# Two-layer graph kernel: degree and scaled rows per row block, y turned in half steps, new engine orders

## The chip, the cores and the metric

One Trainium2 chip with eight cores. Each core works on one element of the batch of eight, with no exchange between them. The time is the device time of the slowest core, in microseconds; a result is the median over several runs. The profile is one execution, taken on its slowest core. PE is TensorE, DVE is VectorE, ACT is ScalarE, POOL is GpSimd, SP is SyncE.

## What is computed

Per core: x has 2048 rows of 64, adj is a 2048 x 2048 matrix, U is 2048 x 16. In short form:

```python
# layer one
Ws = 0.5 * (adj + adj.T)
K = Ws * sigmoid(U @ U.T)
d = rsqrt(maximum(K.sum(-1), 1e-12))
y = w_scale * (K * d[:, None] * d[None, :]) @ x
x = layernorm(x + y)
# layer two
A = adj + eye
x = layernorm(x + (A @ x) / A.sum(-1))
```

K is symmetric, so only its upper half is made from adj, block by block, and the lower half is turned (transposed) on PE.

## The kernel before

Rows are cut into 16 blocks of 128 (`m`), columns into 4 chunks of 512 (`c`). Blocks are taken in nine groups: block 0, block 1, then pairs (2,3), (4,5) up to (14,15) (L20). For each block and each chunk at or right of the diagonal there is a strip: 40 in all, numbered in `STRIPS` (L134). Strips 8 to 15 belong to blocks 2 and 3, 16 to 21 to blocks 4 and 5, 36 and 37 to blocks 12 and 13, 38 and 39 to blocks 14 and 15.

The matrix is loaded by SyncE alone, tile after tile, in a fixed order (L939). SyncE's queue then waits once, for the products that still read the place of x's second copy, and loads that copy, `x_res`, there (L954, L955); after it come only the stores of the output.

Layer one in steps, each named in the order lists:
- `strip s` on PE turns the four (or fewer) blocks of adj below the diagonal into a bank (L542); `strip s` on DVE adds the straight blocks to it (L760).
- `gate s` on PE multiplies U's parts (L551), and on ACT takes the sigmoid (L651).
- `k s` on DVE multiplies both and 0.5, and sums the row into `row_parts` (L772).
- `turn g.h` and `own g` on PE turn finished blocks of K of group g for the rows of group h (L577, L570), and ACT copies them and sums their rows (L672, L662).
- `degree` on DVE sums a group's `row_parts` (L784). `z` on POOL takes the maximum with a small number, the power -0.5, and scales the group's rows of x by it (L887, L889, L894).
- `prod m.pair` on PE multiplies the scaled rows of block m with K's row, for a pair of chunks, into `acc` (L559). 32 of them; each increments `product_done` by one when it ends.
- `y pair` on PE turns y, which ACT has copied from `acc` in two halves (L588, L680).
- `center n` and `scale n` on DVE are the first layernorm, for two blocks at a time, with the power between them on POOL (L802 to L820, L908). `center 0` waits also for `x_res` (L798).

Layer two's products are `layer m.n` on PE (L601), which wait for the normalised x of block m; n is one of four pieces of the output. Then follow `out`, `norm`, `second` and `last` for each piece.

What sets the order: every engine works through its list (`PE_ORDER`, `ACT_ORDER`, `DVE_ORDER`, `POOL_ORDER`) strictly in turn, and waits on counting semaphores whose values are worked out from places in these lists. Six banks of PSUM are used in turn, in PE's order, by strip, gate, turn and own; a step waits until the bank's user six places before is done (L506). A product's number is its place among the products in PE's order:

```python
PRODUCT_NO = {u[1]: n for n, u in enumerate(u for u in PE_STEPS if u[0] == "prod")}
...
    return 1 + max(PRODUCT_NO[(m, p)] for m in blocks for p in pairs)
...
            sp.wait_ge(product_done, products_of(range(2 * G, 3 * G), [1]))
            sp.dma_start(x_res, x).then_inc(xres_in, 16)
```

## Time and profile before

| | us |
|---|---|
| median of 3 runs | 119.1 |
| lowest, highest | 118.58, 119.5 |
| span of the profiled execution, slowest core | 117.4 |
| spans of the eight cores | 115.7 to 117.4 |

| engine | busy us | share |
|---|---|---|
| PE | 104.4 | 89% |
| DVE | 81.8 | 70% |
| ACT | 51.6 | 44% |
| POOL | 30.3 | 26% |

The span runs from the first to the last instruction of the core; the device time has a little around it. A PE that reads as busy isn't at its peak, since the ends of its pipelined matmuls are modelled. A share over the whole span says little by itself: the loads fill the first 64 us, layer one's products reach to 81 us, and layer two takes the rest.

### The profile page before, as it was taken

To read this page: it belongs to the slowest core of one execution; us is meant where nothing else is said; L and a number is where in the kernel's file an instruction comes from. 1 tells how busy PE (TensorE), PEld (TensorE's weight loads), DVE (VectorE), ACT (ScalarE), POOL (GpSimd) and SP (SyncE) were. 2 spreads that over 40 slices of the span, in tenths; PEclk is the share of its full clock that TensorE was granted. 3 is DMA by queue.
4 is the path that set the end of the run, shared out by engine and by line. 5 is a ranking of instruction groups with operands and counts; after the bars stand their busy time and mean duration, and the time that the engine had idled before them with its cause. 6 is when DMAs were issued, how large, how long until landed. Compare 5 with 4: busy or idle time off the path is not lost.

```text
span 117.4 us, 2383 instructions; the slowest of 8 cores (115.7 to 117.4 us)
## 1 busy us (share of the span) xinstructions
PE 104.4 (89%) x790; PEld 64.2 (55%) x790; DVE 81.8 (70%) x298; ACT 51.6 (44%) x212; POOL 30.3 (26%) x62
## 2 busy tenths in 40 slices
PE   5938679989699999999999999999999999999910
PEld 4825464454454769545474743333566666689700
DVE  1699999949777499885866862127999002989871
ACT  5455595897666579238579674022000002010000
POOL 2000023240025005106037457103544100053121
PEclk9999999999999999999999999999999999999995
DMA  2799899999999999999982001400000000000301
GB/s 61 200 242 270 257 317 346 345 335 288 305 349 308 315 336 334 316 330 329 338 311 92 0 0 27 155 6 0 0 0 3 6 0 0 0 0 6 134 0 45
DMA packets 8220, 19.68 MB, mean 168 GB/s; under 512 B 1040, under 2 KB 2320, under 8 KB 8208
## 3 DMA queue, kind: packets, MB, share of 16 engines
q1 hardware_dynamic: 8064, 19.47, 53.0%
q8 instruction: 6, 0.10, 0.3%
q10 hardware_dynamic: 144, 0.07, 0.2%
q14 instruction: 6, 0.05, 0.1%
HBM read 19.01 MB, written 0.52 MB: 166 GB/s over the span
## 4 chain that ended last, share of the span: by engine, by line
PE 61%; DMA 12%; SPq 12%; DVE 6%; issue 4%; POOL 2%; POOLq 1%; DVEq 0%
PE acc L559 22%; PE acc L601 18%; DMA v_sb<-in_v 12%; SPq L942 11%; PE banks L577 9%; PE banks L542 7%; PE banks L551 2%; POOL rstd L914 2%; PE banks L588 1%; PE banks L611 1%; PE banks L570 1%; DVE k_sb L847 1%; PE banks L601 1%; DVE k_sb L772 1%; POOLq L319 1%
## 5 line engine op out<-in xcount | busy, mean ns | idle before, releaser
L559 PE MATMUL acc<-k_sb,z_sb 128*64 128x512 f32 x128 | 30.6, 603 | 0.0
L760 DVE TENSOR_TENSOR banks<-v_sb,banks 128x512 f32<-128x512 f32 (+3 forms) x36 | 20.8, 603 | 9.5 <-PE banks L542 9.3
L672 ACT ACTIVATE k_sb<-banks 128x256 f32<-128x256 f32 (+1 forms) x71 | 23.2, 355 | 8.1 <-PE banks L577 8.0
L651 ACT ACTIVATE k_sb<-banks 128x512 f32<-128x512 f32 (+3 forms) x36 | 17.9, 535 | 9.6 <-PE banks L551 8.4
L772 DVE SCALAR_TENSOR_TENSOR k_sb<-banks,k_sb 128x512 f32<-128x512 f32 (+3 forms) x36 | 20.9, 598 | 0.8 <-ACT k_sb L651 0.3
L601 PE MATMUL acc<-v_sb,u_both 128*64 128x256 f32 (+1 forms) x184 | 21.3, 389 | 0.0
L542 PE MATMUL banks<-ident,v_sb 128*128 128x128 f32 x120 | 17.9, 275 | 2.0 <-DVE k_sb L772 1.1
L601 PEld LDWEIGHTS acc<-v_sb,u_both 128*64 128x64 f32 x184 | 13.0, 137 | 7.6 <-issue 0.9
L542 PEld LDWEIGHTS banks<-ident,v_sb 128*128 128x128 f32 x120 | 13.7, 140 | 5.9 <-issue 3.0
L577 PE MATMUL banks<-ident,k_sb 128*128 128x128 f32 x113 | 16.4, 274 | 0.0
L672 ACT ACTIVATION_READ_ACCUMULATOR k_sb<-banks 128x1 f32 x71 | 15.7, 223 | 0.0
L559 PEld LDWEIGHTS acc<-k_sb,z_sb 128*64 128x64 f32 x128 | 7.9, 136 | 13.6 <-issue 11.6
L577 PEld LDWEIGHTS banks<-ident,k_sb 128*128 128x128 f32 x113 | 13.1, 141 | 2.3 <-issue 1.6
L551 PE MATMUL banks<-u_both 128*128 128x512 bf16 (+3 forms) x40 | 12.3, 350 | 2.2 <-DVE k_sb L772 1.2
L900 POOL TENSOR_TENSOR v_sb<-v_sb,ident 128x128 f32<-128x128 f32 x16 | 8.1, 513 | 20.1 <-DVE banks L760 20.1
L685 ACT ACTIVATE k_sb<-acc 128x512 f32<-128x512 f32 (+1 forms) x2 | 1.0, 490 | 21.0 <-PE acc L601 21.0
L887 POOL TENSOR_SCALAR d_sb<-deg 128x2 f32<-128x2 f32 (+1 forms) x9 | 2.0, 219 | 30.8 <-DVE deg L784 30.8
L914 POOL TENSOR_TENSOR rstd<-var,minus_half 128x2 f32<-128x2 f32 (+2 forms) x4 | 4.5, 1130 | 19.2 <-DVE var L852 19.2
L908 POOL TENSOR_TENSOR rstd<-var,minus_half 128x2 f32<-128x2 f32 x8 | 5.6, 697 | 11.9 <-DVE var L811 11.9
L551 PEld LDWEIGHTS banks<-u_both 128*128 128x128 bf16 x40 | 3.6, 98 | 8.9 <-DVE k_sb L772 3.9
L601 PE MATMUL banks<-v_sb,u_both 128*64 128x128 f32 x128 | 7.6, 274 | 0.0
L601 PEld LDWEIGHTS banks<-v_sb,u_both 128*64 128x64 f32 x128 | 7.0, 137 | 0.4 <-issue 0.2
(61 smaller groups left out, 94.4 us busy)
## 6 DMA issues: line engine op xcount, KB each, us to landing
v_sb<-in_v SPq DMA_DIRECT2D x21, 512.0 KB, 16.7
v_sb<-in_v SPq DMA_DIRECT2D x20, 256.0 KB, 7.6
k_sb<-in_w SPq DMA_DIRECT2D x2, 512.0 KB, 18.1
k_sb<-in_x SPq DMA_DIRECT2D x1, 512.0 KB, 3.3
v_sb<-in_v SPq DMA_DIRECT2D x2, 128.0 KB, 6.4
z_sb<-in_x SPq DMA_DIRECT2D x2, 128.0 KB, 10.9
z_sb<-in_x SPq DMA_DIRECT2D x1, 256.0 KB, 17.9
out_x<-k_sb SPq DMA_DIRECT2D x1, 256.0 KB, 2.0
```

The lines of the kernel that those rows point to most:

```text
L542: t = pe.transpose(bank[:, q * P:(q + 1) * P], v_block(strip_first(m, c) + q, m), ident[:, :])
L551: pe.matmul(bank_of("gate", (s,))[:, 0:width], u_stat[:, m * P:(m + 1) * P], u_move[:, first * P:first * P + width], start=True, stop=True ...
L559: mm = pe.matmul(acc[C * h:C * (h + 1), pair, :], z_sb[:, place(m), :], k_row(m, 2 * pair + h), start=(m == 0), stop=True, skip_group_chec ...
L577: t = pe.transpose(bank[:, at:at + P], block_of_k(r, q), ident[:, :])
L601: mm = pe.matmul(y2_bank[n][C * h:C * (h + 1), at:at + (end - q) * P], z1[:, place(m), 0:C], v_two(m, q + h * G, end + h * G), start=(m == ...
L651: act.activation(strip(m, c), bank, ACT.Sigmoid).then_inc(gate_ready, 1)
L672: act.activation(dst, src, ACT.Copy, accum_out=row_parts[:, place(q), turned_slot(g):turned_slot(g) + 1]).then_inc(kt_kept, 1)
L760: v.tensor_tensor(out, rows, other, ALU.add).then_inc(s_ready, 1)
L772: v.scalar_tensor_tensor(out=dst, in0=both, scalar=0.5, in1=factor, op0=ALU.mult, op1=ALU.mult, accum_out=row_parts[:, place(m), slot:slot ...
L900: g.tensor_tensor(block, block, ident[:, :], ALU.add).then_inc(diag_added, 1)
L914: g.tensor_tensor(of_piece(rstd, piece), of_piece(var, piece), of_piece(minus_half, piece), ALU.pow).then_inc(rstd2_ready, 1)
L942: sp.dma_start(dst, src).then_inc(tile_in[t], 16)
```

## The change

Degree and z now go by block, 16 of each: `dve_degree` reduces one row of `row_parts` once that block's own last strip is in, and `pool_z` does its three operations on one block. `LAST_STRIP` and `turned_for` go by block too; the first block of a pair needs no `own` copy. A product of block m waits for z of block m. `pe_y_turned` and `act_y` take the half as an argument, so that each half of y is a step of its own in the lists. All four order lists are new in layer one; the PE list is the same from `layer2.0` on. The waits of SyncE are as before. In the diff the two orders of ACT are left out.

```diff
@@ -134,7 +134,7 @@
 STRIPS = [(m, c) for g in range(NGR) for c in range(quad_group(g), NC_) for m in blocks_of(g)]
 NS = len(STRIPS)
 STRIP_NO = {s: n for n, s in enumerate(STRIPS)}
-LAST_STRIP = [max(n for n, (m, c) in enumerate(STRIPS) if group_of(m) == g) for g in range(NGR)]
+LAST_STRIP = [max(n for n, (r, c) in enumerate(STRIPS) if r == m) for m in range(NB)]
 
 
 def strip_first(m, c):
@@ -190,18 +190,18 @@
 
 
 PE_ORDER = """
-    move0 stat0 move3 move1 gate0 move2 strip0 strip1 gate1 gate2 gate3 stat1 strip2 gate4 gate5 gate6 gate7
-    strip3 gate8 gate9 gate10 strip4 turn0.2 gate11 stat2 strip5 stat3 gate12 turn0.1 strip6 gate13 prod0.0
-    gate14 strip7 gate15 strip8 gate16 turn0.4 gate17 prod0.1 strip9 turn0.5 gate18 gate19 turn0.7 gate20
-    strip10 strip11 turn1.2 prod1.1 gate21 turn1.8 strip12 gate22 gate23 gate24 strip13 gate25 gate26 turn0.8
-    strip14 strip15 own2 prod1.0 gate27 turn1.5 turn1.6 turn1.7 gate28 turn1.4 turn0.3 strip16 strip17 turn0.6
-    prod3.0 prod2.0 prod3.1 strip18 turn2.4 turn3.4 strip19 turn2.3 turn1.3 gate29 strip20 strip21 prod2.1 own3
-    turn2.8 turn2.7 strip22 turn2.5 strip23 turn2.6 strip24 own4 strip25 prod4.1 prod5.1 strip26 turn3.8 strip27
-    prod5.0 prod4.0 turn3.7 turn3.6 turn3.5 strip28 strip29 gate30 prod6.1 prod7.1 turn4.7 turn4.5 gate31
-    prod6.0 prod7.0 own5 gate32 turn4.6 gate33 strip32 strip33 turn4.8 turn5.6 turn5.7 own6 gate34 gate35 gate36
-    prod8.1 prod9.0 prod9.1 gate37 strip36 turn5.8 turn6.8 strip37 strip38 turn6.7 gate38 own7 prod11.1 prod11.0
-    gate39 turn7.8 strip39 own8 prod10.1 prod13.0 prod12.0 prod10.0 prod15.0 prod14.0 prod8.0 prod13.1 y0
-    prod15.1 prod14.1 prod12.1 layer0.0 layer1.0 y1 layer2.0 layer3.0 layer0.1 layer1.1 layer4.0 layer5.0
+    move0 stat0 move3 move1 gate0 move2 strip0 gate1 gate2 gate3 strip1 gate4 gate5 gate6 strip2 gate7 turn0.2
+    strip3 gate8 gate9 strip4 stat1 gate10 gate11 stat2 strip5 gate12 turn1.2 gate13 gate14 strip6 prod0.1
+    turn0.1 gate15 gate16 stat3 strip7 turn0.7 gate17 strip8 gate18 prod0.0 gate19 strip9 turn0.8 strip10
+    turn0.6 gate20 gate21 strip11 prod1.1 gate22 turn0.4 strip12 turn0.3 turn0.5 prod1.0 turn1.6 gate23 turn1.7
+    strip13 turn1.8 gate24 own2 strip14 gate25 turn1.4 turn1.5 gate26 strip15 gate27 turn1.3 gate28 strip16
+    strip17 prod2.1 prod2.0 prod3.0 strip18 strip19 own3 prod3.1 turn2.8 strip20 turn2.3 gate29 turn2.4 strip21
+    turn2.7 turn3.4 turn2.6 turn2.5 strip22 strip23 strip24 prod4.1 prod4.0 prod5.1 strip25 strip26 own4 turn3.5
+    turn3.8 strip27 turn3.7 prod5.0 turn3.6 strip28 strip29 gate30 prod6.1 prod6.0 prod7.1 own5 turn4.5 turn5.6
+    gate31 prod7.0 gate32 gate33 strip32 turn4.6 turn4.7 turn4.8 strip33 turn5.7 gate34 turn5.8 gate35 prod8.1
+    prod9.1 prod9.0 prod8.0 gate36 own6 gate37 strip36 strip37 turn6.7 turn6.8 strip38 gate38 prod10.0 prod11.0
+    own7 turn7.8 strip39 gate39 own8 prod11.1 prod12.1 prod12.0 prod13.0 prod14.0 prod15.0 prod13.1 y0.0 y0.1
+    prod10.1 prod15.1 prod14.1 layer0.0 y1.0 y1.1 layer1.0 layer2.0 layer3.0 layer0.1 layer1.1 layer4.0 layer5.0
     layer2.1 layer6.0 layer7.0 layer8.0 layer9.0 layer10.0 layer11.0 layer12.0 layer13.0 layer14.0 layer15.0
     layer3.1 layer4.1 layer5.1 out0 layer6.1 layer7.1 layer8.1 layer9.1 layer10.1 layer11.1 layer12.1 layer13.1
     layer14.1 layer15.1 layer0.2 layer1.2 layer2.2 layer3.2 out1 layer4.2 layer5.2 layer6.2 layer7.2 layer8.2
@@ -210,28 +210,29 @@
     layer15.3 out3
 """
 ACT_ORDER = """
 ...
 """
 DVE_ORDER = """
-    move0 stat0 move3 move1 move2 strip0 strip1 k0 k1 stat1 strip2 k2 strip3 k3 strip4 degree0 k4 stat2 strip5
-    stat3 k5 strip6 k6 strip7 strip8 k7 k8 degree1 strip9 k9 strip10 strip11 k10 k11 strip12 k12 strip13 k13
-    strip14 strip15 k14 k15 degree2 strip16 strip17 k16 k17 strip18 k18 strip19 k19 strip20 strip21 k20 k21
-    degree3 strip22 k22 strip23 k23 strip24 strip25 k24 k25 strip26 k26 strip27 k27 degree4 strip28 strip29 k28
-    k29 strip30 strip31 k30 k31 degree5 strip32 strip33 k32 k33 strip34 strip35 k34 k35 degree6 strip36 k36
-    strip37 strip38 k37 k38 degree7 strip39 k39 degree8 center0 scale0 center1 center2 scale1 center3 scale2
-    center4 scale3 center5 scale4 center6 scale5 center7 scale6 scale7 norm0 norm1 last0 last1 norm2 norm3 last2
-    last3
+    move0 stat0 move3 move1 move2 strip0 k0 strip1 k1 strip2 k2 strip3 k3 strip4 degree0 k4 stat1 stat2 strip5
+    k5 strip6 k6 stat3 strip7 strip8 k7 degree1 k8 strip9 k9 strip10 k10 strip11 k11 strip12 k12 strip13 k13
+    strip14 k14 degree2 strip15 k15 degree3 strip16 strip17 k16 k17 strip18 strip19 k18 k19 strip20 k20 strip21
+    degree4 k21 strip22 degree5 strip23 k22 strip24 k23 k24 strip25 k25 strip26 k26 degree6 strip27 k27 degree7
+    strip28 k28 strip29 k29 strip30 k30 strip31 degree8 k31 strip32 k32 degree9 strip33 k33 strip34 k34 strip35
+    degree10 k35 degree11 strip36 k36 strip37 degree12 strip38 k37 k38 degree13 strip39 degree14 k39 degree15
+    center0 scale0 center1 scale1 center2 center3 scale2 center4 scale3 center5 scale4 scale5 center6 center7
+    scale6 scale7 norm0 norm1 last0 last1 norm2 norm3 last2 last3
 """
 POOL_ORDER = """
-    diagonal0 diagonal1 z0 diagonal2 z1 diagonal3 z2 diagonal4 diagonal5 z3 diagonal6 diagonal7 z4 diagonal8
-    diagonal9 z5 diagonal10 diagonal11 z6 diagonal12 diagonal13 diagonal14 z7 diagonal15 z8 ones0 first0 first1
-    first2 first3 first4 first5 first6 first7 second0 second1 second2 second3
+    diagonal0 z0 diagonal1 z1 z2 diagonal2 z3 diagonal3 diagonal4 diagonal5 z4 z5 z6 diagonal6 z7 diagonal7
+    diagonal8 z8 diagonal9 z9 z10 z11 diagonal10 z12 diagonal11 z13 z14 ones0 z15 diagonal12 diagonal13
+    diagonal14 first0 diagonal15 first1 first2 first3 first4 first5 first6 first7 second0 second1 second2
+    second3
 """
 
 def steps(order):
@@ -257,9 +258,11 @@
 COPIES_BEFORE = [sum(copies_of(u) for u in TURNS[:n]) for n in range(len(TURNS) + 1)]
 
 
-def turned_for(g):
-
-    return max([COPIES_BEFORE[TURN_NO[u] + 1] for u in TURNS if u == ("own", (g,)) or u[0] == "turn" and u[1][1] == g], default=0)
+def turned_for(m):
+
+    g = group_of(m)
+    return max([COPIES_BEFORE[TURN_NO[u] + 1] for u in TURNS
+                if u == ("own", (g,)) and m > GROUPS[g][0] or u[0] == "turn" and u[1][1] == g], default=0)
 
 
 
@@ -480,10 +483,6 @@
         def of_chunk(ap, c, q0=0, q1=G):
             return by_chunk(ap)[:, c // 2, c % 2, q0:q1]
 
-        def of_group(ap, g):
-            q = GROUPS[g][0] % G
-            return of_chunk(ap, quad_group(g), q, q + size_of(g))
-
         def spread(ap):
             return ap.unsqueeze(2).to_broadcast([P, ap.shape[1], C])
 
@@ -552,9 +551,8 @@
                       start=True, stop=True).then_inc(logit_ready, 1)
 
         def pe_product(pe, m, pair):
-            g = group_of(m)
-            pe_wait(pe, z_ready, g + 1)
-            pe_wait(pe, kt_kept, turned_for(g))
+            pe_wait(pe, z_ready, m + 1)
+            pe_wait(pe, kt_kept, turned_for(m))
             for h in range(2):
                 mm = pe.matmul(acc[C * h:C * (h + 1), pair, :], z_sb[:, place(m), :], k_row(m, 2 * pair + h),
                                start=(m == 0), stop=True, skip_group_check=True, tile_position=(0, C * h))
@@ -578,15 +576,14 @@
                     at += P
             t.then_inc(kt_ready, 1)
 
-        def pe_y_turned(pe, pair):
+        def pe_y_turned(pe, pair, half):
 
             pe_wait(pe, k_ready, NS)
             pe_wait(pe, kt_kept, COPIES_BEFORE[-1])
-            for half in range(2):
-                pe_wait(pe, y_out, 2 * pair + half + 1)
-                for q in range(2 * half, 2 * half + 2):
-                    t = pe.transpose(yn_bank[half][:, pair, q * P:(q + 1) * P], y_sb[:, pair, q * P:(q + 1) * P], ident[:, :])
-                t.then_inc(yn_ready, 1)
+            pe_wait(pe, y_out, 2 * pair + half + 1)
+            for q in range(2 * half, 2 * half + 2):
+                t = pe.transpose(yn_bank[half][:, pair, q * P:(q + 1) * P], y_sb[:, pair, q * P:(q + 1) * P], ident[:, :])
+            t.then_inc(yn_ready, 1)
 
         def pe_layer2(pe, m, n):
             pair, q0, q1 = PIECES[n]
@@ -672,12 +669,11 @@
                 act.activation(dst, src, ACT.Copy,
                                accum_out=row_parts[:, place(q), turned_slot(g):turned_slot(g) + 1]).then_inc(kt_kept, 1)
 
-        def act_y(act, pair):
+        def act_y(act, pair, half):
 
             act.wait_ge(product_done, max(products_of(range(NB), [pair]), products_of(range(NB // 2), range(PAIRS))))
-            for half in range(2):
-                at = slice(half * CW // 2, (half + 1) * CW // 2)
-                act.activation(y_sb[:, pair, at], acc[:, pair, at], ACT.Copy).then_inc(y_out, 1)
+            at = slice(half * CW // 2, (half + 1) * CW // 2)
+            act.activation(y_sb[:, pair, at], acc[:, pair, at], ACT.Copy).then_inc(y_out, 1)
 
         def act_y2(act, n):
             pair, q0, q1 = PIECES[n]
@@ -778,10 +774,11 @@
             dst = (u_stat if part == "stat" else u_move)[:, k * CW:(k + 1) * CW]
             v.tensor_copy(dst, bank_of(part, (k,))).then_inc(split_kept, 1)
 
-        def dve_degree(v, g):
-            v.wait_ge(k_ready, LAST_STRIP[g] + 1)
-            v.wait_ge(kt_kept, turned_for(g))
-            v.tensor_reduce(of_group(deg, g), of_group(row_parts, g), AX.X, ALU.add).then_inc(deg_ready, 1)
+        def dve_degree(v, m):
+            v.wait_ge(k_ready, LAST_STRIP[m] + 1)
+            if turned_for(m):
+                v.wait_ge(kt_kept, turned_for(m))
+            v.tensor_reduce(deg[:, place(m):place(m) + 1], row_parts[:, place(m), :], AX.X, ALU.add).then_inc(deg_ready, 1)
 
         def dve_ln1_center(v, n):
 
@@ -792,7 +789,7 @@
             done = n * LN1_STEPS
             if n == 0:
                 v.wait_ge(scale_in, 16)
-                v.wait_ge(z_step, NGR * Z_STEPS)
+                v.wait_ge(z_step, NB * Z_STEPS)
                 v.tensor_scalar(scaled_d[:, :], d_sb[:, :], scale_sb[:, 0:1], None, ALU.mult).then_inc(scaled_ready, 1)
                 v.wait_ge(scaled_ready, 1)
                 v.wait_ge(xres_in, 16)
@@ -880,18 +877,17 @@
                     dve_ln2_scale(v, *what)
 
 
-        def pool_z(g, n):
-
-            d, rows = of_group(d_sb, n), of_group(z_sb, n)
-            g.wait_ge(deg_ready, n + 1)
-            g.tensor_scalar(d, of_group(deg, n), EPS_DEG, None, ALU.max).then_inc(z_step, 1)
-            g.wait_ge(z_step, n * Z_STEPS + 1)
-            g.tensor_tensor(d, d, of_group(minus_half, n), ALU.pow).then_inc(z_step, 1)
-            for k, (first, end) in enumerate(X_PARTS):
-                if any(first <= place(m) < end for m in blocks_of(n)):
-                    g.wait_ge(x_in[k], 16)
-            g.wait_ge(z_step, n * Z_STEPS + 2)
-            g.tensor_tensor(rows, rows, spread(d), ALU.mult).then_inc(z_ready, 1)
+        def pool_z(g, m):
+
+            at = place(m)
+            d = d_sb[:, at:at + 1]
+            g.wait_ge(deg_ready, m + 1)
+            g.tensor_scalar(d, deg[:, at:at + 1], EPS_DEG, None, ALU.max).then_inc(z_step, 1)
+            g.wait_ge(z_step, m * Z_STEPS + 1)
+            g.tensor_tensor(d, d, minus_half[:, at:at + 1], ALU.pow).then_inc(z_step, 1)
+            g.wait_ge(x_in[next(k for k, (first, end) in enumerate(X_PARTS) if first <= at < end)], 16)
+            g.wait_ge(z_step, m * Z_STEPS + 2)
+            g.tensor_tensor(z_sb[:, at, :], z_sb[:, at, :], d.to_broadcast([P, C]), ALU.mult).then_inc(z_ready, 1)
 
         def pool_diagonal(g, m):
```

## Rows read from the trace of the kernel before

**Rows 1.** Page: busy time of PE, then PE and DMA in 40 equal slices

```profile
PE 104.4 (89%) x790; PEld 64.2 (55%) x790; DVE 81.8 (70%) x298; ACT 51.6 (44%) x212; POOL 30.3 (26%) x62
...
PE   5938679989699999999999999999999999999910
...
DMA  2799899999999999999982001400000000000301
```

**Rows 2.** The chain of waits in order of time: start us, us, what

```profile
70.93 7.02 PE acc L559 x32
77.95 0.59 PE banks L588 x4
78.53 2.73 PE acc L559 x12
81.26 1.72 PE acc L601 x8
...
83.56 14.87 PE acc L601 x136
```

**Rows 3.** Busy time of each engine in three stretches (us from the span's start)

```profile
24.89:30.91 6.02, 5.03 (x32) 3.00 (x32) 5.05 (x11) 5.17 (x22) 0.14 (x1) 1.00 0.99 289
30.91:36.11 5.20, 5.06 (x35) 3.38 (x35) 3.34 (x10) 3.41 (x24) 1.35 (x3) 1.00 1.00 346
36.11:77.88 41.77, 41.77 (x259) 23.18 (x259) 27.44 (x79) 25.07 (x123) 14.15 (x31) 1.00 0.66 217
```

**Rows 4.** DVE's degree line: duration ns min/median/max, first and last start

```profile
L784 DVE TENSOR_REDUCE deg<-row_parts x9: 155/174/176, 16.8 to 72.0; 128x2 f32<-128x20 f32 x7, 128x1 f32<-128x10 f32 x2
```

**Rows 5.** POOL's z, one block and a pair: start us, us, line, operation

```profile
23.29 0.23 POOL L887 TENSOR_SCALAR d_sb<-deg 128x1 f32<-128x1 f32 x1 [0.57 <-DVE deg L784]
...
24.33 0.29 POOL L894 TENSOR_TENSOR z_sb<-z_sb,d_sb 128x64 f32<-128x64 f32 x1
...
34.48 0.23 POOL L887 TENSOR_SCALAR d_sb<-deg 128x2 f32<-128x2 f32 x1 [9.45 <-DVE deg L784]
...
35.65 0.40 POOL L894 TENSOR_TENSOR z_sb<-z_sb,d_sb 128x128 f32<-128x128 f32 x1
```

**Rows 6.** DVE, one strip and its k: start us, us, line, operation

```profile
28.30 0.70 DVE L760 TENSOR_TENSOR banks<-v_sb,banks 128x512 f32<-128x512 f32 x1
29.03 0.69 DVE L772 SCALAR_TENSOR_TENSOR k_sb<-banks,k_sb 128x512 f32<-128x512 f32 x1
...
29.65 0.69 DVE L760 TENSOR_TENSOR banks<-v_sb,banks 128x512 f32<-128x512 f32 x1
```

**Rows 7.** ACT, the second copy of y

```profile
81.31 0.66 ACT L680 ACTIVATE k_sb<-acc 128x256 f32<-128x256 f32 x2 [3.51 <-PE acc L559]
```

**Rows 8.** SyncE's queue around 72 us

```profile
71.98 0.33 SPq L955 DMA_DIRECT2D k_sb<-in_x  x1
```

**Rows 9.** Page, DMA issues: KB each, median us from issue to landing

```profile
k_sb<-in_x SPq DMA_DIRECT2D x1, 512.0 KB, 3.3
```

**Rows 10.** DVE in the first layernorm

```profile
78.47 0.48 DVE L802 SCALAR_TENSOR_TENSOR k_sb<-banks,scaled_d,k_sb 128x64 f32<-128x64 f32 x2 [4.61 <-PE banks L588]
...
80.44 0.29 DVE L820 TENSOR_TENSOR u_both<-k_sb,rstd 128x128 f32<-128x128 f32 x1 [0.62 <-POOL rstd L908]
80.65 0.47 DVE L802 SCALAR_TENSOR_TENSOR k_sb<-banks,scaled_d,k_sb 128x64 f32<-128x64 f32 x2
...
83.17 0.31 DVE L820 TENSOR_TENSOR u_both<-k_sb,rstd 128x128 f32<-128x128 f32 x1
```

**Rows 11.** PE's last matmul

```profile
111.78 0.33 PE L611 MATMUL banks<-ident,k_sb 128*128 128x128 f32 x1 [0.38 <-ACT k_sb L685]
```

**Rows 12.** Stretches behind it: busy time by engine, then PEclk, DMA share, GB/s

```profile
112.20:114.00 1.80, 0.00 (x0) 0.00 (x0) 1.70 (x10) 0.00 (x0) 0.00 (x0) 1.00 0.00 0
114.00:115.00 1.00, 0.00 (x0) 0.00 (x0) 0.61 (x4) 0.00 (x0) 0.69 (x1) 0.53 0.00 0
```

**Rows 13.** PE's warm-up line at launch, by stretch

```profile
1.40:3.00 1.60, 1.57 (x8) 1.32 (x9) 1.00 0.55 115
...
4.80:6.00 1.20, 0.87 (x8) 0.56 (x6) 1.00 0.95 275
```

More of the change, by code:

```diff
@@ L212 @@
 ACT_ORDER = """
-    stack1 gate0 gate1 gate2 gate3 gate4 gate5 gate6 gate7 gate8 gate9 gate10 turn0.2 gate11 gate12 turn0.1
-    gate13 gate14 gate15 gate16 turn0.4 gate17 turn0.5 gate18 gate19 turn0.7 gate20 turn1.2 gate21 turn1.8
-    gate22 gate23 gate24 gate25 gate26 turn0.8 own2 gate27 turn1.5 turn1.6 turn1.7 turn1.4 turn0.3 turn0.6
-    gate28 turn2.4 turn3.4 turn2.3 turn1.3 gate29 own3 turn2.8 turn2.7 turn2.5 turn2.6 own4 turn3.8 turn3.7
-    turn3.6 turn3.5 gate30 turn4.7 turn4.5 gate31 own5 gate32 turn4.6 gate33 turn4.8 turn5.6 turn5.7 own6 gate34
@@ L218 @@
-    gate35 gate36 gate37 turn5.8 turn6.8 turn6.7 gate38 own7 gate39 turn7.8 own8 y0 y1 out0 out1 out2 out3
-    store0
+    stack1 gate0 gate1 gate2 gate3 gate4 gate5 gate6 turn0.2 gate7 gate8 gate9 gate10 gate11 turn1.2 gate12
+    gate13 gate14 turn0.1 gate15 gate16 gate17 turn0.7 gate18 gate19 turn0.8 gate20 gate21 turn0.6 turn0.4
+    gate22 turn0.3 turn0.5 turn1.6 gate23 turn1.7 turn1.8 gate24 own2 gate25 turn1.4 turn1.5 gate26 gate27
+    turn1.3 gate28 own3 turn2.8 turn2.3 turn2.4 gate29 turn2.7 turn3.4 turn2.6 turn2.5 own4 turn3.5 turn3.8
@@ L220 @@
+    gate30 turn3.7 turn3.6 own5 turn4.5 gate31 turn5.6 gate32 gate33 turn4.6 turn4.7 gate34 turn4.8 turn5.7
+    gate35 turn5.8 gate36 own6 gate37 turn6.7 gate38 turn6.8 own7 gate39 turn7.8 own8 y0.0 y0.1 y1.0 y1.1 out0
+    out1 out2 out3 store0
 """
 DVE_ORDER = """
-    move0 stat0 move3 move1 move2 strip0 strip1 k0 k1 stat1 strip2 k2 strip3 k3 strip4 degree0 k4 stat2 strip5
-    stat3 k5 strip6 k6 strip7 strip8 k7 k8 degree1 strip9 k9 strip10 strip11 k10 k11 strip12 k12 strip13 k13
-    strip14 strip15 k14 k15 degree2 strip16 strip17 k16 k17 strip18 k18 strip19 k19 strip20 strip21 k20 k21
```

## The prediction, made before the change was run

> **What bounds the kernel now.** I read the page first, to see which engine has no room [rows 1]: PE is busy 104.4 of 117.4 us, and from the slice at 32 us to the one that ends at 111 us its digit is always 9; the transfers stop near 64 us, so behind that no tile can be late. The chain of waits in order of time [rows 2] then shows what sets the end: from 70.93 to 98 us it is PE alone, products, the turning of y and layer two in one unbroken line. Whatever makes PE idle there is paid in full; whatever fills a hole of PE ahead of it is earned in full. PE busy by stretch [rows 3] shows where the holes are: 6.02 - 5.03 = 1.0 us between 24.89 and 30.91 us, 0.1 us up to 36.11, none from there to 77.88. DVE (27.4 of 41.8 us), ACT (25.1) and POOL (14.2) have room in that last stretch.
>
> A diff of hand-written orders must be read against every wait that it does not edit, because counting semaphores are reached by position. So after the profile I went through the waits on `product_done`, one by one, with the new order of products.
>
> **Part 1, degree and scaled rows per block.** DVE gets 16 reductions of 155 ns in place of seven of 174 and two of 155 [rows 4]: 2.48 - 1.53 = +0.95 us. It lies in DVE's idle time of the last stretch of [rows 3] and costs nothing while that cover lasts. POOL's chain for one block runs from 23.29 to 24.62 us, 1.33 us; for a pair from 34.48 to 36.05, 1.57 us [rows 5]. Seven pairs become fourteen singles: 7 x (2.66 - 1.57) = +7.6 us on POOL, on top of 14.2 busy in 41.8 us. A first block is ready 0.24 us earlier than its pair was, a second about 1.1 us later. The tightest place is the last: after own8 I reckon 1.4 us until degree14 is in, then 2.66 us and the ones' memset, some 4.2 us in all; PE reaches prod15.0 five products later, 5 x 0.88 = 4.4 us (7.02 us for eight [rows 2]). Hidden, by 0.2 us. The Trainium skill (VectorE: DVE Perf Modes, "The TRN2 errata") speaks against such splitting: a small operation pays a fixed latency each time. The rows agree, 155 against 174 ns for half the work; both give the same +0.95 us.
>
> **Part 2, the products pulled ahead.** Ahead of strip14 (whose tile lands at 30.9 us) the new PE order holds four more turns (0.22 us each), prod1.0 (0.88) and own2 (0.11), and two gates fewer (0.44): +1.43 us of work for 1.0 us of holes. So strip14 starts about 0.5 us later, with 1.43 us less behind it. But DVE now alternates strip and k, at 0.72 + 0.62 us each (28.30, 29.03, 29.65 [rows 6]), and the six banks are reused at other places: turn1.4 takes the bank of strip13 and gate27 that of strip14, and I get waits of about 0.5 and 0.2 us there, none before. Followed through, PE starts prod2.1 at about 35.5 us where the old kernel started its next product at 36.1, with 0.2 us more work done: a lead of 0.8. From there both orders hold the same work up to y0. I take a lead of 0.7 us at y0; between 0 (the new waits use it up) and 1.5 us (all holes of [rows 3] filled and the drains with them).
>
> **Part 3, y in half steps.** y0.0 y0.1 and y1.0 y1.1 still stand side by side in both orders, so the split itself does nothing. y1 now has one layer step ahead of it, not two: 0.86 us (1.72 for two [rows 2]), while ACT's two copies take 0.66 us from 81.31 [rows 7]. Covered; nothing.
>
> **Part 4, the term that decides: x's second load.** SyncE waits for the products of blocks 8 to 11, pair 1 (`products_of(range(2 * G, 3 * G), [1])`), because x_res lies over the quad that they read. Before, the last of them in PE's order is prod10.1, the 22nd of 32 products, right behind own8. In the new order prod10.1 is the 30th and stands behind y0.0 y0.1. The diff does not touch this wait. In numbers:
> - Before: prod10.1 starts at 70.93 [rows 2], the load is issued at 71.98 [rows 8], 1.05 us later, and lands 3.3 us after its issue [rows 9], at 75.3. center0 starts at 78.47 [rows 10], when y0 is turned. Slack 3.2 us.
> - After: the first product behind y0 starts at 78.53 - 0.7 = 77.83; issue 78.88; landing 82.2. center0, at the head of DVE with all else behind it, can't start before.
> - From center0's start to x1's first block is 80.44 + 0.29 - 78.47 = 2.26 us [rows 10], the pow on POOL within it. layer0.0 starts at 82.2 + 2.3 = 84.5 us, where the chain of before has 81.26 [rows 2]. +3.2 us. PE, at layer0.0 by 80.56, idles 3.9 us. In general: +3.9 less the lead.
> - Behind it no further stall: scale1, 2.2 us after scale0 (the pair center and scale is 2.18 us when the pow isn't covered), is there at 86.7, and layer0.0, y1 and layer1.0 hold PE until 84.5 + 0.86 + 0.59 + 0.86 = 86.8. Later pairs cost DVE 1.5 us, a center of 1.26 (two from 80.65 to 83.17 [rows 10]) and a scale of 0.21, against 1.72 for two layer steps. PE is again unbroken to the end, so all of it is paid.
>
> **Part 5, the clock.** An idle PE of 3.9 us doesn't occur before. In the tail, PE's last matmul is at 111.78 [rows 11] and the granted clock, 1.00 up to 114, is 0.53 in the stretch behind [rows 12]: it fell about 2 us after PE stopped. So I expect the fall from 2.4 to 1.2 GHz here too. What the lower level costs is seen at launch: the warm-up's matmuls take 1.57 us for eight in the first stretch and 0.87 us for eight after 4.8 us [rows 13], about half speed, and 3.4 us of work lie between 1.4 and 4.8. If as much falls behind the wait, 1.7 us is lost; where the fall comes while PE still idles, part of it is free, about a quarter in the mean. Term: +1.3 us. From below 0 (no fall), from above 3.4 (twice as long low). The Trainium skill (TensorE: Matmul & The Clock Gate, "Part 1: The HAM clock gate") says that recent activity sets the gate, with just two levels and the low one the default. By it the term is paid, without it the sum is 1.3 us less; the tail of the trace agrees.
>
> **Sum.** 117.4 + 3.9 - 0.7 + 1.3 = 121.9 us for the profiled execution. That execution lies 1.7 us under the median of 119.1 (the span runs from first to last instruction), so 123.6 us.
>
> **Rivals.**
> - The late load, but no fall of the clock: 117.4 + 3.2, 122.3 as a median. For it: cores differ in when the fall comes, and the gap is only twice the 2 us. Against it: eight cores, and the slowest counts.
> - The late load, and PE low for twice as long: 1.7 us more than the forecast's full 1.7, near 125.7. It needs PE's share of work behind the wait to be too thin at first; PE is dense there.
> - Not slower: the load is not late, because its wait is met with prod11.1 (the 23rd product) as before, or it lands before center0 asks. Then the lead remains, 119.1 - 0.7 = 118.4. It decides at one point: the issue of x_res must come before about 74.4 us (77.7 less 3.3). Against it: products finish in PE's order and the count is 30.
> - The same without the late load, and with all holes filled: 119.1 - 1.5 = 117.6, faster.
> - The change does what it says only in part 1, and the new waits on banks recur in each stage, as turn1.4's does: 0.2 to 0.5 us each, the lead gone and turned over. With the late load 119.1 + 3.9 + 1.3 = 124.3 and up to 125; inside the range.
>
> **How the numbers follow.** Late load with the clock's fall, lead of 0 to 1.5: 0.68, 122.8 to 124.7. Late load without a fall: 0.16, 121.5 to 123. Late load, long low: 0.07. Load not late: 0.06 at 118.4, 0.03 faster. The prediction is the likeliest case's, 123.6. Its own range is 122.8 to 124.7; with the cases beside it, leaving out those without a late load and most of the long low one, 121.4 to 125.4. Within 1% (1.2 us, about what a measurement of this kernel tells from no change) is 117.9 to 120.3: 0.06; faster 0.03; slower 0.91.
>
> **What would show it.** Right: SyncE's issue at line of `x_res` near 79 us, not 72; in the waits, DVE's line of center waiting near 4 us for a DMA from in_x; the chain of waits passing through that DMA; a hole of PE of about 3.9 us ahead of the first layer step, and a granted clock of about 0.5 in a few us behind it on most cores; POOL with 16 chains of 1.3 us and no product waiting for z for more than 0.3 us; strip14 near 31.4 us. Wrong: the issue near 72 us; or a hole smaller than 2 us; or a lead at y0 below 0, which would mean that the bank waits of part 2 recur.

## The result, and the profile after

The changed kernel takes 126.06 us (median, 125.88 to 126.88) against 119.23 in the runs beside it: ratio 1.056, 95% interval 1.0525 to 1.0594. Slower by 5.6%, where 3.7% was forecast. The profiled execution has a span of 124.4 us on core 6; before it was 117.4 on core 4.

Page of the changed kernel: busy time, then PE, PEclk and DMA in 40 slices of 3.1 us.

```profile
PE 107.2 (86%) x785; PEld 64.8 (52%) x790; DVE 83.7 (67%) x305; ACT 51.8 (42%) x212; POOL 34.8 (28%) x83
...
PE   5968499899899889999999999904999999999910
...
PEclk9999999999999999999999999995599999999995
DMA  2999999999999999999810000140000000000301
```

PE's row answers to [rows 1]. It has a hole in slices 27 and 28, where before it had none behind 32 us, and PEclk shows 5 in slices 28 and 29. DMA shows a transfer in slices 26 and 27, just ahead of the hole and into it.

The chain of waits in order of time, around y0 and the first layernorm (start us, us, what), answers to [rows 2]:

```profile
71.59 6.16 PE acc L557 x28
77.75 0.59 PE banks L585 x4
78.34 1.03 PE acc L557 x4
...
79.39 3.74 DMA k_sb<-in_x
...
83.22 0.47 DVE k_sb L799 x2
...
84.46 0.72 POOL rstd L904
...
85.20 0.55 DVE u_both L817
...
85.79 1.98 PE acc L598 x4
87.77 1.05 PE banks L585 x4
88.82 16.67 PE acc L598 x140
```

Before, this stretch was PE alone. Now the chain leaves PE after prod10.1 (it ends at 79.4), goes through SyncE's load of x's second copy for 3.74 us, through center0, the pow on POOL and scale0, and comes back to PE at 85.79. The line numbers are three or four smaller than before: L598 is layer two's product, L817 scale, L951 the load.

Waits of the changed kernel (engine, line, what for: us in total, times, longest):

```profile
DVE k_sb L799 <- DMA k_sb<-in_x: 7.6, 1, 7.6
...
PE acc L598 <- DVE u_both L817: 4.7, 1, 4.7
...
PE banks L541 <- DMA v_sb<-in_v: 2.7, 4, 1.5
```

SyncE's queue, which answers to [rows 8]:

```profile
79.39 0.33 SPq L951 DMA_DIRECT2D k_sb<-in_x  x1
```

Busy time in stretches of the changed kernel (length, then PE, PEld, DVE, ACT, POOL, PEclk, DMA share, GB/s); the first three answer to [rows 3], the rest to [rows 12]:

```profile
24.00:31.00 7.00, 6.54 (x44) 4.33 (x46) 4.74 (x13) 5.31 (x33) 0.63 (x2) 1.00 0.96 313
31.00:36.00 5.00, 4.57 (x32) 2.81 (x32) 4.83 (x13) 4.46 (x24) 1.97 (x6) 1.00 0.98 326
36.00:50.00 14.00, 13.35 (x90) 8.30 (x87) 9.67 (x29) 6.68 (x32) 3.99 (x11) 1.00 1.00 320
...
80.50:84.00 3.50, 0.57 (x4) 0.00 (x0) 0.78 (x6) 0.66 (x2) 0.00 (x0) 0.99 0.48 150
84.00:85.79 1.79, 0.00 (x0) 0.00 (x0) 1.12 (x6) 0.00 (x0) 1.13 (x2) 0.50 0.00 0
85.79:88.75 2.96, 2.96 (x9) 1.02 (x9) 2.29 (x15) 0.00 (x0) 0.71 (x1) 0.50 0.00 0
88.75:92.00 3.25, 3.25 (x19) 1.52 (x20) 3.15 (x21) 0.00 (x0) 1.57 (x3) 0.69 0.00 0
92.00:105.00 13.00, 13.00 (x124) 8.47 (x122) 4.87 (x29) 0.60 (x1) 2.61 (x4) 1.00 0.01 2
```

Read the last five from the top: PE stops, the granted clock is at 1.00 and then at 0.50 (1.2 of 2.4 GHz), PE starts again at 0.50, and is back at 1.00 by 92 us. From 85.79 to 88.75 it got through four instructions of layer two and four of y1's turning, in 1.98 and 1.05 us by the chain, where [rows 2] has 0.86 (half of its 1.72) and 0.59.

Three starts tell the whole difference apart: y0's first transpose, layer two's first matmul, the end. On the slowest cores: before 77.88, 3.21 later, 36.30 later; after 77.68, 8.11 later, 38.64 later. So -0.2, +4.9 and +2.3 us: 7.0 us in all. The same for each run below, as means over its eight cores, from its profiled execution:

| kernel | y0 starts | y0 to layer0.0 | layer0.0 to end | median us |
|---|---|---|---|---|
| before | 77.07 | 3.21 | 36.3 | 119.2 |
| changed | 76.80 | 7.65 | 38.6 | 126.06 |
| changed, prod10.1 early | 77.86 | 3.16 | 36.3 | 120.1 |
| before, prod10.1 late | 77.54 | 8.11 | 38.0 | 126.48 |
| changed, x's copy elsewhere | 77.28 | 3.21 | 36.2 | 119.08 |
| changed, hole filled (26) | 77.22 | 9.11 | 36.3 | 125.07 |
| changed, prod10.1 early, prod12.1 late | 77.30 | 3.21 | 36.2 | 119.43 |
| changed, hole filled (19) | 77.12 | 7.73 | 36.3 | 124.07 |
| split alone on the old orders | 79.57 | 3.21 | 36.3 | 121.66 |
| changed, prod10.1 in the middle | 77.59 | 4.59 | 36.7 | 122.20 |
| y in half steps alone | 77.46 | 3.21 | 36.3 | 119.51 |

The kernel before ran beside each, at 119.2 to 119.7 us. y0's start differs by 1.5 us and more between the cores of one run, since tiles land at different times on each. Its mean over the cores is also no fine measure: three kernels with the same steps ahead of y0 (changed, copy elsewhere, hole filled with 19) have 76.80, 77.28 and 77.12, so differences of 0.5 us say little.

### The profile page after: what moved, and what is told of

Read it like the earlier page. It is cut to its first block, busy times and chain, and to the rows that moved or that the text cites. A ratio compares the mean times of both kernels' runs of the same rounds, so it can differ in the third digit from the quotient of the medians.

```text
span 124.4 us, 2421 instructions; the slowest of 8 cores (122.1 to 124.4 us)
## 1 busy us (share of the span) xinstructions
PE 107.2 (86%) x785; PEld 64.8 (52%) x790; DVE 83.7 (67%) x305; ACT 51.8 (42%) x212; POOL 34.8 (28%) x83
## 4 chain that ended last, share of the span: by engine, by line
PE 48%; SPq 20%; DMA 18%; DVE 6%; issue 4%; POOL 2%; POOLq 1%; DVEq 0%
PE acc L598 19%; SPq L938 18%; PE acc L557 16%; DMA v_sb<-in_v 15%; PE banks L575 5%; PE banks L541 3%; DMA k_sb<-in_x 3%; POOL rstd L910 1%; PE banks L585 1%; PE banks L550 1%; SPq L947 1%; PE banks L608 1%; DVE k_sb L844 1%; PE banks L598 1%; PE banks L568 1%
## 5 line engine op out<-in xcount | busy, mean ns | idle before, releaser
L598 PE MATMUL acc<-v_sb,u_both 128*64 128x256 f32 (+1 forms) x184 | 23.3, 412 | 4.7 <-DVE u_both L817 4.7
L756 DVE TENSOR_TENSOR banks<-v_sb,banks 128x512 f32<-128x512 f32 (+3 forms) x36 | 21.4, 604 | 7.5 <-PE banks L541 7.3
L541 PE MATMUL banks<-ident,v_sb 128*128 128x128 f32 x120 | 18.4, 276 | 2.8 <-DMA v_sb<-in_v 2.7
L598 PEld LDWEIGHTS acc<-v_sb,u_both 128*64 128x64 f32 x184 | 13.1, 142 | 13.7 <-DVE u_both L817 5.6
L885 POOL TENSOR_SCALAR d_sb<-deg 128x1 f32<-128x1 f32 x16 | 3.5, 220 | 38.9 <-DVE deg L781 38.9
L550 PE MATMUL banks<-u_both 128*128 128x512 bf16 (+3 forms) x35 | 11.0, 345 | 1.2 <-DVE u_both L775 0.9
L896 POOL TENSOR_TENSOR v_sb<-v_sb,ident 128x128 f32<-128x128 f32 x16 | 7.1, 457 | 9.3 <-DVE banks L756 9.3
L887 POOL TENSOR_TENSOR d_sb<-d_sb,minus_half 128x1 f32<-128x1 f32 x16 | 9.1, 571 | 1.3
L799 DVE SCALAR_TENSOR_TENSOR k_sb<-banks,scaled_d,k_sb 128x64 f32<-128x64 f32 x16 | 3.7, 275 | 7.6 <-DMA k_sb<-in_x 7.6
L598 PE MATMUL banks<-v_sb,u_both 128*64 128x128 f32 x128 | 7.6, 274 | 0.0
```

What stands on the lines that cost most here:

```text
L541: t = pe.transpose(bank[:, q * P:(q + 1) * P], v_block(strip_first(m, c) + q, m), ident[:, :])
L550: pe.matmul(bank_of("gate", (s,))[:, 0:width], u_stat[:, m * P:(m + 1) * P], u_move[:, first * P:first * P + width], start=True, stop=True ...
L598: mm = pe.matmul(y2_bank[n][C * h:C * (h + 1), at:at + (end - q) * P], z1[:, place(m), 0:C], v_two(m, q + h * G, end + h * G), start=(m == ...
L756: v.tensor_tensor(out, rows, other, ALU.add).then_inc(s_ready, 1)
L887: g.tensor_tensor(d, d, minus_half[:, at:at + 1], ALU.pow).then_inc(z_step, 1)
L896: g.tensor_tensor(block, block, ident[:, :], ALU.add).then_inc(diag_added, 1)
```

## The experiments

The theory: the load of x's second copy is late, because its wait counts prod10.1, and PE first idles for it and then pays in clock. The rival: the new orders with their bank waits, or the split of degree and z, carry the loss.

**prod10.1 back to its early place.** The changed kernel, one product moved in PE's order:

```diff
-    own7 turn7.8 strip39 gate39 own8 prod11.1 prod12.1 prod12.0 prod13.0 prod14.0 prod15.0 prod13.1 y0.0 y0.1
-    prod10.1 prod15.1 prod14.1 layer0.0 y1.0 y1.1 layer1.0 layer2.0 layer3.0 layer0.1 layer1.1 layer4.0 layer5.0
+    own7 turn7.8 strip39 gate39 own8 prod10.1 prod11.1 prod12.1 prod12.0 prod13.0 prod14.0 prod15.0 prod13.1 y0.0 y0.1
+    prod15.1 prod14.1 layer0.0 y1.0 y1.1 layer1.0 layer2.0 layer3.0 layer0.1 layer1.1 layer4.0 layer5.0
```

> The changed kernel, with prod10.1 alone moved in PE's order, from behind y0.1 to right behind own8, where the kernel before has it; everything else of the change stays. Theory (late load): SyncE's wait is met by prod11.1, the load of x's second copy is issued near 73 us and not at 79.39, center0 waits for y0 alone, the hole of PE ahead of layer two and the low clock behind it are gone: 118.9 us, between 118.3 and 119.5, so 7.2 us under the changed kernel (126.06). Rival (the new orders, the bank waits or the split degree and z carry the loss): the time stays above 124.

Measured: 120.1 us, ratio to before 1.0065 (1.0039 to 1.009). 6 us of the 6.8 are gone by moving one product, so the rival falls. But it is 0.6 us above the range that I gave. Its waits say why:

```profile
PE acc L598 <- DVE u_both L817: 0.6, 1, 0.6
```

Two products stand behind y0 now, 2.5 us with y0's own turning, where the layernorm of the first blocks needs 3.16 us from y0's start to layer0.0; three covered it. So 0.9 us of product moved ahead of y0 and PE then waited. That is tested below, by giving the third product back.

**prod10.1 late in the kernel before.** The converse, with nothing else of the change:

```diff
-    gate39 turn7.8 strip39 own8 prod10.1 prod13.0 prod12.0 prod10.0 prod15.0 prod14.0 prod8.0 prod13.1 y0
-    prod15.1 prod14.1 prod12.1 layer0.0 layer1.0 y1 layer2.0 layer3.0 layer0.1 layer1.1 layer4.0 layer5.0
+    gate39 turn7.8 strip39 own8 prod13.0 prod12.0 prod10.0 prod15.0 prod14.0 prod8.0 prod13.1 y0
+    prod10.1 prod15.1 prod14.1 prod12.1 layer0.0 layer1.0 y1 layer2.0 layer3.0 layer0.1 layer1.1 layer4.0 layer5.0
```

> The kernel before, with prod10.1 alone moved behind y0; no other part of the change. Theory: the load of x's second copy becomes as late as in the changed kernel, PE idles some 4 to 4.7 us ahead of layer0.0 and runs at the lower clock behind it: 126.3 us (125 to 127). Rival: the late load is only a part, and the rest of the change carries more than 2 us: under 124.

Measured: 126.48 us, ratio 1.0618 (1.0564 to 1.0671). The old kernel with this one product moved is as slow as the changed one. Its chain passes through the same load (layer0.0 and layer1.0 are one piece here):

```profile
79.22 1.03 PE acc L559 x4
...
80.27 4.20 DMA k_sb<-in_x
...
86.88 3.68 PE acc L601 x8
```

Behind y0 the loss is of the same kind as in the changed kernel: in the mean 8.11 us from y0 to layer0.0 (7.65 there; the load took 3.5 to 4.3 us here) and 38.0 us to the end (38.6). Ahead of y0 the move has a small price of its own, which prod10.1 had covered, a wait for a scaled block:

```profile
PE acc L559 <- POOL z_sb L894: 0.6, 1, 0.6
```

**x's second copy elsewhere.** All orders of the change kept, prod10.1 late too; only the place of the copy and the wait for it:

```diff
-        x_res = quad(2, 2)[:, 0:NB * C].rearrange("p (n c) -> p n c", c=C)
+        x_res = quad(1, 2)[:, NB * C:2 * NB * C].rearrange("p (n c) -> p n c", c=C)
...
-            sp.wait_ge(product_done, products_of(range(2 * G, 3 * G), [1]))
+            sp.wait_ge(product_done, max(products_of(range(2 * G, 3 * G), [0]), products_of(range(G, 2 * G), [1])))
```

> The changed kernel with all its orders, but x's second copy lies over the second half of the quad of chunks (1,2), which is free after prod11.0; SyncE's wait is met there and is the only other edit. Theory: the load is issued near 71 us, the time is that of the kernel with prod10.1 early, 118.9 us (118.3 to 119.5), which shows that it is the load and not the place of the product that costs. Rival (prod10.1 behind y0 is itself the cost, or the orders are): above 121.

Measured: 119.08 us, ratio 0.9974 (0.9945 to 1.0003). SyncE's queue and the chain of waits:

```profile
71.76 0.33 SPq L951 DMA_DIRECT2D k_sb<-in_x  x1
```

```profile
78.85 0.59 PE banks L585 x4
79.44 2.73 PE acc L557 x12
82.17 0.86 PE acc L598 x4
```

The load is issued 7.1 us ahead of y0's turning, and PE is unbroken again. So the product behind y0 costs nothing by itself; the wait that counts it did.

**The hole filled with idle matmuls.** The changed kernel, the load as late as ever:

```diff
+FILL = 26
...
+                    if what == (0, 0):
+                        for _ in range(FILL):
+                            pe.matmul(banks[0:32, 5, 0:P], ones[:, :], ident[:, :], start=True, stop=True,
+                                      skip_group_check=True, tile_position=(0, 0))
```

> The changed kernel, its late load untouched, with 26 idle matmuls of the warm-up's kind (52 instructions of about 0.11 us, 5.7 us in all) on PE between prod14.1 and layer0.0, into a bank that nobody uses then. Theory: the hole of PE stays as long but is filled with work, the granted clock stays at 1.00, and what is saved is the price of the low clock alone: 2.0 to 2.6 us, so 123.7 us. Rival (the low clock costs the 1.3 us that I had put down, and the rest is elsewhere): 124.8. If the clock's fall cost nothing: 126.1 or more.

Measured: 125.07 us (1.0438 to 1.0494 of before). The clock stayed at 1.00 on all cores, and from layer0.0 to the end it is 36.3 us, as before. But layer0.0 starts 9.11 us behind y0: I had taken PE's hole for the whole time from prod10.1 to layer0.0, forgot that two products lie in it, and layer0.0 came 1.5 us later than in the changed kernel. The time, 125.07, is so above the 123.7 that I expected. So it was run again with 19 in place of 26:

> As the kernel with the filled hole, with 19 idle matmuls in place of 26: 4.1 us, which end before x's first block is ready, where 5.7 us ran over by 1.0. Theory: the clock stays at 1.00 and layer0.0 starts where it does in the changed kernel, 7.6 us behind y0; 124.0 us (123.6 to 124.4), so the low clock's price is 2.1 us (my term was 1.3). Rival (filling PE slows the layernorm or the load beside it, and the 1.0 us was that): 125.

Measured: 124.07 us, ratio 1.0368 (1.0306 to 1.0429). Stretches of 3 us of this kernel, the load and the layernorm within them:

```profile
81.00:84.00 3.00, 3.00 (x25) 2.19 (x22) 0.44 (x3) 0.66 (x2) 0.00 (x0) 1.00 0.49 175
84.00:87.00 3.00, 3.00 (x25) 2.20 (x23) 2.30 (x15) 0.00 (x0) 1.13 (x2) 1.00 0.00 0
87.00:90.00 3.00, 3.00 (x22) 1.62 (x22) 2.34 (x15) 0.00 (x0) 1.30 (x2) 1.00 0.00 0
```

PE busy throughout, clock 1.00, layer0.0 7.73 us behind y0 in the mean, as in the changed kernel (7.65); on two of the eight cores PE still waited, 0.7 and 0.2 us. That start alone doesn't show that the filling slowed nothing, because on the other six it is the filling that ends last. But the load took 3.3 us in the mean of the eight cores in both kernels, and center0 to the end of scale0 2.52 us in both. So nothing beside PE was slowed, and what the filling gave back, 2.0 us in the medians and 2.3 in the mean of layer0.0 to end, is the price of the low clock.

**prod10.1 early and prod12.1 late in exchange.** Three products behind y0 again:

```diff
-    own7 turn7.8 strip39 gate39 own8 prod11.1 prod12.1 prod12.0 prod13.0 prod14.0 prod15.0 prod13.1 y0.0 y0.1
-    prod10.1 prod15.1 prod14.1 layer0.0 y1.0 y1.1 layer1.0 layer2.0 layer3.0 layer0.1 layer1.1 layer4.0 layer5.0
+    own7 turn7.8 strip39 gate39 own8 prod10.1 prod11.1 prod12.0 prod13.0 prod14.0 prod15.0 prod13.1 y0.0 y0.1
+    prod12.1 prod15.1 prod14.1 layer0.0 y1.0 y1.1 layer1.0 layer2.0 layer3.0 layer0.1 layer1.1 layer4.0 layer5.0
```

> The changed kernel with prod10.1 right behind own8, as in the run before, and prod12.1 moved in exchange from ahead of y0 to behind it, so that three products cover the first layernorm again. Theory: the 1.0 us by which the kernel with only prod10.1 moved (120.1) lay above the one with x's second copy elsewhere (119.08) is the third product missing behind y0: this kernel comes to 119.1 us (118.8 to 119.5), layer0.0 3.2 us behind y0 and y0 0.9 us earlier. Rival (the load, issued some 2 us later than in the kernel with the copy elsewhere, still costs something): 119.8 or more.

Measured: 119.43 us, ratio 0.9986 (0.9951 to 1.0022), layer0.0 3.21 us behind y0, no wait ahead of it. The third product accounts for the loss of the first experiment to within 0.3 us; the load, issued 4.2 us ahead of y0 here and 7.1 in the kernel with the copy elsewhere, costs nothing in either.

**The split alone.** The change's code with the old orders; each pair's degree and z replaced by its blocks' one after the other, for instance (against the kernel before, the lines cut short at ` ...`):

```diff
-    strip14 strip15 k14 k15 degree2 strip16 strip17 k16 k17 ...
+    strip14 strip15 k14 k15 degree2 degree3 strip16 strip17 k16 k17 ...
...
-    diagonal0 diagonal1 z0 diagonal2 z1 diagonal3 z2 diagonal4 ...
+    diagonal0 diagonal1 z0 diagonal2 z1 diagonal3 z2 z3 diagonal4 ...
```

> The code of the change (degree and z by block, y by halves) with the orders of the kernel before: at each place of a pair's degree or z stand the two blocks', one behind the other. Theory: the y split is nothing; of the z's, the second block of each pair comes about 1.1 us later than its pair did. Where the old order asks for that block at once (prod3.0 first of the pair, prod5.1 second), PE waits: 0.6 to 1.5 us in all, so 120.2 us (119.6 to 120.8). If POOL's chain were hidden everywhere: 119.5, as before. If it piled up at the end: above 121.

Measured: 121.66 us, ratio 1.0187 (1.0118 to 1.0256). The loss is 2.2 us, not 0.7: the direction is right, my range too low; the time is where I had put the case that z's pile up at the end (above 121). PE's waits for z, and where they fall:

```profile
PE acc L556 <- POOL z_sb L889: 1.6, 4, 0.9
```

```profile
37.63 2.79 PE L556 MATMUL acc<-k_sb,z_sb 128*64 128x512 f32 x12 [0.86 <-POOL z_sb L889]
...
69.97 1.94 PE L556 MATMUL acc<-k_sb,z_sb 128*64 128x512 f32 x8 [0.22 <-POOL z_sb L889]
...
74.06 2.79 PE L556 MATMUL acc<-k_sb,z_sb 128*64 128x512 f32 x12 [0.31 <-POOL z_sb L889]
77.02 3.22 PE L556 MATMUL acc<-k_sb,z_sb 128*64 128x512 f32 x14 [0.17 <-POOL z_sb L889]
```

The kernel before has no such wait in the total of the same view. I had counted the one at 37.63, where prod3.0 asks for the second block first; the others, 0.7 us together, are the late chain, where POOL's single z's queue up behind one another. In the mean of the eight cores PE idles 8.2 us ahead of y0 where it idled 6.3 before, and 1.6 of these 1.9 us are waits for z; y0 starts 2.5 us later. So the split by itself is a loss, and the new orders absorb it: in the changed kernel PE waits for no z on any core.

**prod10.1 in the middle.** Three products ahead of y0:

```diff
-    own7 turn7.8 strip39 gate39 own8 prod11.1 prod12.1 prod12.0 prod13.0 prod14.0 prod15.0 prod13.1 y0.0 y0.1
-    prod10.1 prod15.1 prod14.1 layer0.0 y1.0 y1.1 layer1.0 layer2.0 layer3.0 layer0.1 layer1.1 layer4.0 layer5.0
+    own7 turn7.8 strip39 gate39 own8 prod11.1 prod12.1 prod12.0 prod13.0 prod14.0 prod10.1 prod15.0 prod13.1 y0.0 y0.1
+    prod15.1 prod14.1 layer0.0 y1.0 y1.1 layer1.0 layer2.0 layer3.0 layer0.1 layer1.1 layer4.0 layer5.0
```

> The changed kernel with prod10.1 moved to a middle place, three products ahead of y0's turning (behind prod14.0). Theory: the load is issued 1.7 us ahead of y0's start and lands 1.6 to 2.0 us behind it, 1.0 to 1.4 us later than center0 could have started. layer0.0 then starts 4.2 to 4.6 us behind y0 (3.16 with prod10.1 early, 7.6 in the changed kernel), PE idles some 2 us, and the granted clock does not fall: 121.3 us (120.9 to 121.8). Rival (such a hole already drops the clock): 123 or more.

Measured: 122.2 us (121.43 to 122.91), ratio 1.0222 (1.0137 to 1.0308). layer0.0 starts 4.3 to 5.1 us behind y0, as expected or up to 0.5 us later (the load took 4.02 us on the slowest core). But the clock did not stay up everywhere. Chain, PE's wait and stretches of the slowest core:

```profile
76.54 4.02 DMA k_sb<-in_x
...
83.22 1.08 PE acc L598 x4
```

```profile
PE acc L598 <- DVE u_both L817: 2.6, 1, 2.6
```

```profile
81.00:84.00 3.00, 0.78 (x4) 0.20 (x4) 2.34 (x14) 0.37 (x2) 1.13 (x2) 1.00 0.00 0
84.00:87.00 3.00, 3.00 (x12) 1.19 (x12) 2.30 (x15) 0.00 (x0) 1.21 (x2) 0.62 0.00 0
87.00:90.00 3.00, 3.00 (x26) 1.87 (x24) 2.93 (x20) 0.00 (x0) 1.59 (x3) 0.82 0.00 0
```

On two of the eight cores, this one and core 4, holes of 2.6 and 2.3 us were followed by the low level, and both needed 37.9 us from layer0.0 to the end where the other six needed 36.3; one of those six had a hole of 2.4 us and kept its clock. On the slowest core the fall came when PE was at work again: layer0.0 started at 83.22 us, and the stretch to 84.00 still has a clock of 1.00. These two have the longest spans. So my expectation that such a hole is free of it failed. It is not always the same cores: in the second execution of this kernel the lowest mean clocks, 0.970 and 0.975, are those of cores 1 and 3. A hole of this size falls to the low level on some of them, and the slowest counts.

**What is left of the change.** The copy elsewhere once more, in five rounds, and y's half steps alone on the kernel before (`y0.0 y0.1` for `y0`, `layer0.0 y1.0 y1.1 layer1.0` for `layer0.0 layer1.0 y1`):

> The changed kernel with x's second copy over the quad of chunks (1,2), once more with more rounds, to settle whether what is left of the change is worth anything. Theory: the new orders leave PE 0.3 us less idle ahead of y0 (mean of the cores' y0: 77.07 before, 76.8 in the changed kernel), so the ratio to the kernel before is 0.997, interval within 0.995 to 0.999. Rival (no gain): 1.000.

> The kernel before with y's two half steps alone, and y1's place as in the change: behind layer0.0 and ahead of layer1.0. Theory: the split is nothing and y1 one step earlier is covered: ratio 1.000, layer0.0 3.21 us behind y0 and 36.28 us from there to the end. Rival (y1 waits for ACT's copy): up to 0.5 us more behind layer0.0.

Measured: 118.94 us, ratio 0.9953 (0.9912 to 0.9994), and 119.51 us, ratio 0.9966 (0.9934 to 0.9998). The half steps leave layer0.0 3.21 us behind y0 and 36.3 us to the end, exactly as before, so nothing in the trace stands behind their 0.3%; I take it for what this measurement can't tell. The repaired kernel, at 0.9974 and 0.9953 in two measurements, lies within 0.2% of that. It has the lowest median of all that ran, and whether it gains anything is not settled.

## Why the prediction was wrong

The mechanism was right and is shown from both sides: one product moved in the old kernel makes the loss, one address and its wait changed in the new kernel takes it away. The sign, the place and the chain are as forecast. The time was not: 126.06 lies 0.7 us above the range, because two costs of the sum were too small, the low clock's by 1.0 us and the load's and layernorm's by 1.0, and the gain put against them, the lead, was 0.5 us too large. The steps:

- **Part 1, degree and z: right on cost, and more fragile than I wrote.** The line of degree in the changed kernel, and the last z (first and third of its steps on POOL):

```profile
L781 DVE TENSOR_REDUCE deg<-row_parts x16: 155/164/166, 16.3 to 73.1; 128x1 f32<-128x10 f32 x16
```

```profile
74.24 0.22 POOL L885 TENSOR_SCALAR d_sb<-deg 128x1 f32<-128x1 f32 x1
...
75.26 0.29 POOL L890 TENSOR_TENSOR z_sb<-z_sb,d_sb 128x64 f32<-128x64 f32 x1
```

  16 reductions at 164 ns, z15 ready at 75.55, and prod15.0 five products behind 71.59 (the first line of the changed kernel's chain above), that is at 76.0. Hidden, by 0.4 us where I had 0.2. The split alone on old orders costs 2.2 us, so it is the order that hides it.
- **Part 2, the lead: mis-sized.** 0.7 us at y0, measured 0.2 on the slowest cores and 0.27 in the mean. PE's idle time from 24 us to y0, mean of the eight cores, says the same with less scatter: 1.2 and 1.3 us in two kernels with the old orders (before, y in half steps alone), 0.9 to 1.1 us in four with the new ones (changed, copy elsewhere, both fillings), a lead of 0.1 to 0.4 us. The holes up to 31 us did close, as PE's idle time by stretch shows (mean of eight cores, 24 to 31 us: 1.02 before, 0.28 after). But 0.3 us came back between 31 and 36, by the bank waits that I had named (0.14 before, 0.43 after; on core 6 one wait of 0.4 us of turn1.4 for DVE), and one thing I had not thought of: PE ahead of its time meets tiles that haven't landed. Core 6 waits for tiles 2.7 us in four places, and its stretch from 36 to 50 us has 14.00 - 13.35 = 0.65 us idle, where before there was none.
- **Part 3, y in half steps: right.** Ratio 0.9966 alone, layer0.0 and the end where they were.
- **Part 4, the late load: right in each link, the price 1.0 us short.** Issue at 79.39 (forecast 78.88, the lead's error). Landing 3.74 us later, not 3.3 [rows 9]: 0.4 us. center0 0.1 us behind the landing. center0 to layer0.0 2.57 us, not 2.3, since scale0 took 0.53 us where it took 0.29 [rows 10] (below, on the hardware): 0.3 us. The last 0.2 us is in my reading: I counted from 81.26, the chain's time for layer0.0 [rows 2], and its first matmul starts at 81.09. PE idle 4.7 us, forecast 3.9; y0 to layer0.0 4.9 us more than before, forecast 3.9. One sign I had wrong: center0's line waits 7.6 us for the load, not near 4, because DVE has had nothing else to do since 75.6 us.
- **Part 5, the clock: the term that was most mis-sized.** I put 1.3 us: the low level once as long as at launch, a quarter of it inside the hole. layer0.0 to the end grew by 2.3 us, on the slowest core and in the mean of the eight alike (1.5 us on two cores, 2.3 to 2.8 us on the other six, against the mean before), and filling the hole gave 2.0 us in the medians. The quarter was about right, the length was not. By the clocks 0.99 and 0.69 in the stretches above, core 6 was at the low level from 83.9 to 90.8 us, of which 1.9 us lie in the hole; at half speed the 5.0 us behind it cost about 2.5 us. I had this as a rival ("long low", 0.07), on the condition that PE's work behind the wait is thin. It was not thin: PE was busy 2.96 of 2.96 us there, at 0.50. Why the level lasted longer than at launch, and longer on six cores than on two, no run here shows.

In numbers, on the slowest core: lead 0.5, load and layernorm 1.0, clock 1.0. That is the 2.5 us between 123.6 and 126.06. In the means of the eight cores it is 0.4, 0.5 and 1.0 us; most of the other 0.5 us is that core 6, the slowest, is the one whose load took 3.7 us, where the other seven took 3.1 to 3.3. All three went the same way, and the range was made from terms that vary one at a time. Of the rivals, the one without a late load (118.4) is nearly where the repaired kernel stands (119.08); the 0.7 us between them are the lead again, which isn't there in full.

## What to carry to other kernels

When an order is found anew, go through every wait that counts positions in it, above all those of queues that the search doesn't treat as an engine: here a load over a dead buffer waited for one product of low urgency, and moving that product seven places later, behind y0 (from the 22nd to the 29th in the kernel before, from the 23rd to the 30th in the changed one), cost 6% and 5%. If another buffer is dead earlier, moving the copy there repairs it with the order left as it is. A hole in PE ahead of dense work is to be priced with the low clock behind it, and on the slowest core: here 4.7 us of hole cost 7 us.
